# A sorted mixture of experts: each tile's scatter adds its rows to one scratch row per token, and the output is copied from there

## The chip, the cores and the metric

One core of a Trainium2 chip runs the whole program, launched once. The metric is the device time of that core in microseconds (us), lower is better. Three runs of the kernel before gave 378.79, 380.9 and 383.77 us; the median is 380.9 us.

## The reference, cut to what matters

Two decoder layers over x of shape (2, 512, 128), 1024 tokens in all. Each layer adds to x a self attention, a cross attention to a context of 77 rows and a mixture of experts. The change touches the last of these six stages alone, the mixture of the second layer, where every token goes to two of eight experts:

```python
confidences = sigmoid(einsum('bsh,eh->bse', x, conf_w) + conf_b)
bids = confidences * wealth
top_bids, selected_experts = top_k(bids, 2)
routing_weights = softmax(top_bids, axis=-1)
combine = sum(one_hot(selected_experts, 8) * routing_weights[..., None], axis=2)
def ffn(gw, uw, dw):                     # 128 -> 512 -> 128
    g = einsum('bsh,ih->bsi', x, gw); u = einsum('bsh,ih->bsi', x, uw)
    return einsum('bsi,hi->bsh', silu(g) * u, dw)
expert_out = vmap(ffn)(gate_w, up_w, down_w)
output = einsum('ebsh,bse->bsh', expert_out, combine)
x = x + output                           # here the x inside ffn is layernorm(x)
```

So a token's result is its x plus two expert rows, each weighted with its share.

## The kernel before

The program is written engine by engine, one block for each queue (SP, POOL, ACT, DVE, PE), and the order of the work is the order written there; semaphores tie the queues together. There is no scheduler. x stays on chip as four chunks of 128 tokens for each of the two batches, partition p of chunk c being token 128c + p.

The last stage computes only the chosen experts. The 1024 tokens give 2048 rows (token, choice). They are sorted by expert, each expert's rows are padded to whole tiles of 128, and this makes a fixed number of 23 tiles (TILES), 2944 slots, whatever the routing. The steps are:

1. DVE ranks the bids and finds each row's slot (L960 to L998). PE turns this with one-hot matrices (`place` and `mine`, L1434) into a table with one column per tile and one entry per slot; from it DVE makes `to_row`, where the slot's result goes, and `from_row`, which token it reads (L1005 to L1007). POOL makes `mine` (L461, L463). Meanwhile POOL writes the normalised tokens to the DRAM tensor `tokens` (L458) and waits for it (`d_tok`).
2. For each tile k, POOL gathers 128 rows of `tokens` into `xg` by an indirect DMA (L470), four tiles ahead. PE transposes the tile (L1450), ACT copies it to `xgT` (L600), PE does the first layer in 16 matmuls (L1460), ACT applies silu (L609), DVE multiplies (L1053), PE does the second layer in 8 matmuls (L1476), and DVE scales the result by the shares into `yt` (L1028). The PE order is: transpose k+1, first layer k, second layer k-1. DVE also copies the next tile's expert weights from `wall` to `wt` (L1021).
3. POOL scatters `yt` to the DRAM tensor `routed` by an indirect DMA (L479). `routed` has a row for each of the 2048 (token, choice) pairs and 128 spare rows for each tile, for padding slots. So no two writes ever name the same row, and nothing waits for a scatter but the reuse of its `yt` buffer (four of them, semaphores `d_y`) and the end.
4. When all 23 have landed, SP and ACT each read 256 KB twice from `routed` to `back` (L306), DVE adds the two halves to x for each batch (L1063, L1065), and SP and ACT write x to the output (L352, L617).

POOL's loop in the stage is strictly in turn: gather k+4, wait for tile k's `yt` (`t_ye`), scatter k. TensorE also runs filler matmuls of constants (`keep`, L1073) in places where it would otherwise be idle; none stands inside the tile loop.

Of the kernel before, what the change touches and what calls it, by code (L numbers as in the profile page):

```python
# [14 lines left out]
P = 128  # L15
D = 128
B, T = 2, 512
NC = T // P
# [15 lines left out]
F32 = mybir.dt.float32  # L34
# [3 lines left out]
ALU = mybir.AluOpType  # L38
# [22 lines left out]
NQ = B * NC  # L61
ROUTED = 2 * B * T
TILES = (ROUTED + E * (P - 1)) // P
GB, YB = 4, 4
# [19 lines left out]
def build(nc, d, out, stages=6):  # L84
    with ExitStack() as ctx:
        def sb(name, shape, dt=F32):
            return ctx.enter_context(nc.sbuf_tensor(name, shape, dt))

        def sem(name):
            return ctx.enter_context(nc.semaphore(name))  # L90

        def sems(name):
            return [sem(f"{name}{b}") for b in range(B)]
# [23 lines left out]
        tokens = nc.dram_tensor("tokens", (NQ * P, D), F32).ap()  # L117
        routed = nc.dram_tensor("routed", (ROUTED + TILES * P, D), F32).ap()

# [92 lines left out]
        yt = sb("yt", [P, YB, D])  # L212
        back = sb("back", [P, B, 2, NC, D])
        place = sb("place", [P, 2 * NQ, P], BF16)
# [26 lines left out]
        d_x = sems("d_x"); d_id = sem("d_id"); d_wa = sem("d_wa"); d_wr = sem("d_wr"); d_cst = sem("d_cst"); d_w = sem("d_w"); d_r = sem("d_r"); d_w12 = sem("d_w12"); d_out = sem("d_out")  # L241
        mask_ready = sem("mask_ready"); d_f = sem("d_f"); d_back = [sems(f"d_back{k}_") for k in range(2)]
        consts = sem("consts")
# [59 lines left out]

        def fetch_back(engine, b, k):
            at = (k * B + b) * T
            engine.dma_start(back[:, b, k], routed[at:at + T].rearrange("(p c) d -> p c d", c=NC)).then_inc(d_back[k][b], 16)  # L306

        @block.sync
        def _(sp):
# [32 lines left out]
            if stages > 5:  # L342
                sp.wait_ge(s_on[1], 1)
                for e in range(E):
                    sp.dma_start(wall[:, e, 0:2 * I1], d["fgu"][:, e]).then_inc(d_f, 16)
                    sp.dma_start(wall[:, e, 2 * I1:], d["fdn"][:, e]).then_inc(d_f, 16)
                for i in range(YB):
                    sp.wait_ge(d_y[i], 16 * ((TILES - 1 - i) // YB + 1))
                for b in both:
                    fetch_back(sp, b, 0)  # L350
            sp.wait_ge(x_ready[0], stages)
            sp.dma_start(out[0].rearrange("(c p) d -> p c d", p=P), x[:, 0]).then_inc(d_out, 16)  # L352
            sp.wait_ge(d_out, 16 * B)
# [3 lines left out]
        def _(pool):  # L357
# [93 lines left out]
            if stages > 5:  # L451
                for b in both:
                    rstds(5, b)
                for b in both:
                    pool.wait_ge(xn_ready[b], 6 * NC)
                pool.tensor_copy(earlier[:, :], C["earlier"])
                pool.tensor_copy(count[:, :], C["count"]).then_inc(v_ones, 1)
                pool.dma_start(tokens.rearrange("(b p c) d -> p b c d", p=P, c=NC), xn[:, :, :, :]).then_inc(d_tok, 16)  # L458
                pool.wait_ge(d_tok, 16)
# [15 lines left out]
                for k in range(TILES):  # L475
                    if k + GB < TILES:
                        fetch(k + GB)
                    pool.wait_ge(t_ye, k + 1)
                    pool.indirect_dma_start(routed[:, :], bass.IndirectOffsetOnAxis(ap=to_row[:, k:k + 1], axis=0),  # L479
                                            yt[:, k % YB], None).then_inc(d_y[k % YB], 16)  # L480


        @block.scalar
        def _(act):
# [97 lines left out]
            if stages > 5:  # L582
# [20 lines left out]
                for k in range(TILES):  # L603
# [6 lines left out]
                    if k == 0:  # L610
                        turned_tokens(1)
                for i in range(YB):
                    act.wait_ge(d_y[i], 16 * ((TILES - 1 - i) // YB + 1))
                for b in both:
                    fetch_back(act, b, 1)
                act.wait_ge(x_ready[1], stages)
                act.dma_start(out[1].rearrange("(c p) d -> p c d", p=P), x[:, 1]).then_inc(d_out, 16)  # L617


        @block.vector  # L620
        def _(dve):
# [310 lines left out]
            if stages > 5:  # L932
# [62 lines left out]
                link(dve.tensor_copy(inside[:, :], inside_i[:, :]))  # L995
                dve.tensor_tensor(off_tile[:, :], C["chunk"], tile_of[:, :], ALU.subtract)
                dve.tensor_tensor(off_lane[:, :], inside[:, :], C["lane"], ALU.subtract)
# [61 lines left out]
                shared(TILES - 1)  # L1059
                for b in both:  # L1060
                    xs = x[:, b]
                    dve.wait_ge(d_back[0][b], 16)
                    link(dve.tensor_tensor(xs, xs, back[:, b, 0], ALU.add))  # L1063
                    dve.wait_ge(d_back[1][b], 16)
                    dve.tensor_tensor(xs, xs, back[:, b, 1], ALU.add).then_inc(x_ready[b], 1)  # L1065


# [455 lines left out]
def constants():  # L1523
# [10 lines left out]
    j = np.arange(TILES)  # L1534
    spare = (ROUTED + P * j + p[:, None]).astype(np.float32)
    steps = np.tile((P * np.arange(E)).astype(np.float32), (P, 1))
    tiles = np.tile(j.astype(np.float32), (P, 1))
    quarter = P // NC
    chunk = (np.arange(2 * NQ) // NC * NC - 2 * NQ + p[:, None] // quarter).astype(np.float32)
    lane = (p[:, None] % quarter * NC + np.arange(2 * NQ) % NC).astype(np.float32)  # L1540
    down = np.tile((E - np.arange(E)).astype(np.float32), (P, 1))
# [48 lines left out]
```

## Time and profile before

| | |
|---|---|
| Median of 3 runs | 380.9 us (378.79 to 383.77) |
| The profiled execution: time | 379.94 us |
| The profiled execution: span, first to last instruction | 378.1 us |
| PE busy | 344.1 us, 91% |
| DVE busy | 271.9 us, 72% |
| ACT busy | 186.5 us, 49% |
| POOL busy | 151.7 us, 40% |
| Mean granted TensorE clock | 0.983 of full |
| DMA | 20.35 MB, mean 54 GB/s |
| L479 POOL scatters | 23, 22.7 us busy, mean 987 ns |
| L470 POOL gathers | 23, 24.8 us busy, mean 1080 ns |

The span is 1.84 us shorter than the execution's own time, which is 1.0 us below the median. A page of the profile gives averages over six unlike stages; what a change in the last one is worth has to be read from the stretch from 283 us on. The busy time of POOL for an indirect DMA is the time in which it writes the transfer's descriptors, not the time until the data are there: the latter is "DMA to landing", counted from the start of the POOL instruction. "issue" is time in which an engine waited for nothing that the profile shows, such as its own queue's handling of waits.

### The profile page before, as it was taken

To read this page: it belongs to the slowest core of one execution; us is meant where nothing else is said; L and a number is where in the kernel's file an instruction comes from. 1 tells how busy PE (TensorE), PEld (TensorE's weight loads), DVE (VectorE), ACT (ScalarE), POOL (GpSimd) and SP (SyncE) were. 2 spreads that over 40 slices of the span, in tenths; PEclk is the share of its full clock that TensorE was granted. 3 is DMA by queue.
4 is the path that set the end of the run, shared out by engine and by line. 5 is a ranking of instruction groups with operands and counts; after the bars stand their busy time and mean duration, and the time that the engine had idled before them with its cause. 6 is when DMAs were issued, how large, how long until landed. Compare 5 with 4: busy or idle time off the path is not lost. (4 is left out here: it accounts for less than half of the span.)

```text
span 378.1 us, 8390 instructions
## 1 busy us (share of the span) xinstructions
PE 344.1 (91%) x3119; PEld 269.4 (71%) x3129; DVE 271.9 (72%) x602; ACT 186.5 (49%) x484; POOL 151.7 (40%) x170
## 2 busy tenths in 40 slices
PE   8999789988999999999999999979898898999960
PEld 4586467765778856787788788755654698999950
DVE  4767789958745568888988988877768755555622
ACT  1460277740760047989989889961141232232310
POOL 5302999993000028960350000004132566677640
PEclk9999999989999999999999999999999999999995
DMA  6400000000000017561000000009801111111105
GB/s 213 177 3 0 2 0 3 2 2 2 1 0 2 2 32 162 134 137 42 2 2 3 2 2 3 2 3 320 347 2 56 36 35 44 46 42 50 49 29 166
DMA packets 10391, 20.35 MB, mean 54 GB/s; under 512 B 2192, under 2 KB 4752, under 8 KB 10224
## 3 DMA queue, kind: packets, MB, share of 16 engines
q1 hardware_dynamic: 7776, 15.08, 13.2%
q0 software_dynamic: 1616, 3.54, 3.0%
q10 hardware_dynamic: 960, 1.20, 0.9%
q8 instruction: 26, 0.43, 0.5%
q14 instruction: 13, 0.11, 0.1%
HBM read 12.54 MB, written 2.56 MB: 40 GB/s over the span
## 5 line engine op out<-in xcount | busy, mean ns | idle before, releaser
L557 ACT ACTIVATE probT<-ps,snm 128x512 f32<-128x512 f32 (+3 forms) x128 | 66.3, 529 | 10.1 <-DVE snm L873 9.8
L369 POOL TENSOR_SCALAR vare<-mv 128x4 f32<-128x4 f32 x12 | 2.8, 231 | 134.2 <-DVE mv L636 134.2
L873 DVE TENSOR_REDUCE snm<-ps 128x2 f32<-128x512 f32 (+2 forms) x64 | 51.3, 822 | 1.7
L1318 PE MATMUL ps<-khead,reps 96*128 96x368 f32 (+4 forms) x224 | 50.6, 325 | 1.9 <-DMA reps<-qlow 0.2
L1073 PE MATMUL ps<-steady 128*128 128x512 bf16 x178 | 44.5, 395 | 2.0 <-POOL steady L365 1.3
L1318 PEld LDWEIGHTS ps<-khead,reps 96*128 96x128 f32 x224 | 38.0, 195 | 10.8 <-ACT probT L557 5.6
L1460 PE MATMUL ps<-xgT,wt 128*128 128x128 f32 x368 | 45.0, 275 | 0.4 <-ACT xgT L600 0.4
L1339 PE MATMUL ps<-cst,probT 128*128 128x128 f32 x320 | 44.3, 276 | 1.0 <-DVE probT L883 0.4
L1460 PEld LDWEIGHTS ps<-xgT,wt 128*128 128x128 f32 x368 | 42.9, 192 | 0.6 <-ACT xgT L600 0.6
L440 POOL TENSOR_TENSOR khead<-kreps,cst 96x512 fp32r<-96x512 f32 x30 | 30.3, 1038 | 30.0 <-PE ps L1318 21.8
L490 ACT ACTIVATE xnT<-ps 128x512 f32<-128x512 f32 x12 | 7.2, 597 | 66.0 <-PE ps L1081 62.3
L1339 PEld LDWEIGHTS ps<-cst,probT 128*128 128x128 f32 x320 | 34.0, 141 | 2.1 <-DVE probT L883 0.7
L1053 DVE TENSOR_TENSOR fa<-sg,ps 128x512 f32<-128x512 f32 x23 | 15.8, 687 | 25.3 <-ACT sg L609 22.2
L1073 PEld LDWEIGHTS ps<-steady 128*128 128x128 bf16 x188 | 18.6, 102 | 21.0 <-issue 2.8
L870 DVE TENSOR_TENSOR ps<-ps,near 128x288 f32<-128x288 f32 (+1 forms) x48 | 26.4, 551 | 9.8 <-PE ps L1318 9.8
L479 POOL DMA_INDIRECT routed<-yt,to_row x23 | 22.7, 987 | 20.3 <-DVE yt L1028 19.7
L470 POOL DMA_INDIRECT xg<-tokens,from_row x23 | 24.8, 1080 | 10.1 <-issue 6.7
L600 ACT ACTIVATE xgT<-ps 128x128 f32<-128x128 f32 x23 | 6.4, 278 | 40.7 <-PE ps L1450 40.7
L557 ACT ACTIVATION_READ_ACCUMULATOR probT<-ps,snm 128x1 f32 x128 | 26.2, 205 | 0.0
L1476 PE MATMUL ps<-wall,fa 128*128 x184 | 24.5, 276 | 1.1 <-issue 1.1
L1323 PE MATMUL ps<-maskb 128*128 128x144 bf16 (+1 forms) x96 | 24.6, 256 | 0.0
L1476 PEld LDWEIGHTS ps<-wall,fa 128*128 128x128 f32 x184 | 22.4, 192 | 1.5 <-issue 1.5
(253 smaller groups left out, 682.7 us busy)
## 6 DMA issues: line engine op xcount, KB each, us to landing
wall<-in_fgu SPq DMA_DIRECT2D x8, 512.0 KB, 7.9
reps<-qhigh SPq DMA_DIRECT2D x16, 128.0 KB, 2.3
wall<-in_fdn SPq DMA_DIRECT2D x8, 256.0 KB, 8.3
w<-in_w SPq DMA_DIRECT2D x1, 1024.0 KB, 9.4
kreps<-xnTh SPq DMA_DIRECT2D x16, 64.0 KB, 2.0
reps<-qlow SPq DMA_DIRECT2D x8, 128.0 KB, 2.3
cst<-in_cst SPq DMA_DIRECT2D x1, 553.0 KB, 7.0
wts<-in_wts SPq DMA_DIRECT2D x1, 520.0 KB, 7.8
```

The costliest lines, as they stand in the source:

```text
L440: pool.tensor_tensor(khead[:, i], kreps[:, i // QH].bitcast(F32), C["rowhead"][0:KR, i % QH:i % QH + 1].broadcast_to([KR, T]), ALU.mult)\
L470: pool.indirect_dma_start(xg[:, k % GB], None, tokens[:, :], bass.IndirectOffsetOnAxis(ap=from_row[:, k:k + 1], axis=0)).then_inc(d_g[k % ...
L479: pool.indirect_dma_start(routed[:, :], bass.IndirectOffsetOnAxis(ap=to_row[:, k:k + 1], axis=0), yt[:, k % YB], None).then_inc(d_y[k % YB ...
L557: last = act.activation(sprob[:, par, j, at:at + w], ps[:, 2 * par + j, at:at + w], ACT.Exp, bias=snm[:, par, m + j:m + j + 1], accum_out= ...
L870: link(dve.tensor_tensor(two[:, :, at:at + w], two[:, :, at:at + w], near[:, 0:w].unsqueeze(1).broadcast_to([P, 2, w]), ALU.mult))
L873: last = dve.tensor_reduce(snm[:, par, m:m + 2], two[:, :, at:at + w], AX.X, ALU.max, negate=True)
L1073: pe.matmul(dst, steady[:, 0:P], steady[:, :], start=True, stop=True)
L1318: return pe.matmul(dst[:, to:to + k1 - k0], reps[:, b, pair // 2, v, c * P:(c + 1) * P], khead[:, i_, k0:k1], **flags)
L1323: pe.matmul(dst[:, at:at + w], identb, maskb[:, 0:w], start=True, stop=False)
L1339: last = pe.transpose(ps[:, 4 + m % 3, i * P:(i + 1) * P], sprob[:, par, j, i * P:(i + 1) * P], ident)
L1460: last = pe.matmul(ps[:, 2 * (k % 2) + half, i * P:(i + 1) * P], wt[:, k % 2, at:at + P], xgT[:, k % 2], start=True, stop=True)
L1476: last = pe.matmul(ps[:, 4 + k % 2, 0:D], fa[:, k % 2, i], wall[:, bass.ds(e, 1), at:at + D].rearrange("p e n -> p (e n)"), start=(i == 0) ...
```

## The change

There is one scratch DRAM tensor `summed` with one row for each token (1024) and 128 spare rows which all tiles share, instead of `routed`. Before the tiles, SP writes x (the residual) into it, and any finite data into the spare rows. Each tile's scatter adds its rows to the rows it names (`compute_op=ALU.add` on the indirect DMA) instead of overwriting. Since a token is named in two tiles and the spare rows in all, POOL waits before scatter k for scatter k-1 to have landed. The output is then copied from `summed` by one DRAM to DRAM transfer for each batch, from SP and ACT; the reads to `back`, the four additions on DVE and the writes from x are gone. Three things follow: a slot's token number is now 128c + p rather than 4p + c, so `tokens` is written in pieces of 512 bytes (one row) rather than 2 KB (four rows); the offset in `off_tile` becomes a constant, copied by POOL, and its DVE subtraction goes; the table `spare` names the same 128 rows for each tile.

```diff
--- before.py
+++ after.py
@@ -115,7 +115,7 @@
         steady = sb("steady", [P, 512], BF16)
         ps = ctx.enter_context(nc.psum_tensor("ps", [P, 2 * NC, 512], F32))
         tokens = nc.dram_tensor("tokens", (NQ * P, D), F32).ap()
-        routed = nc.dram_tensor("routed", (ROUTED + TILES * P, D), F32).ap()
+        summed = nc.dram_tensor("summed", (NQ * P + P, D), F32).ap()
 
         W = {n: wts[:, a:b] for n, (a, b) in W_AT.items()}
         R = {n: rows[:, a:b] for n, (a, b) in R_AT.items()}
@@ -210,7 +210,6 @@
         sg = sb("sg", [P, 2, NI * P])
         fa = sb("fa", [P, 2, NI, P])
         yt = sb("yt", [P, YB, D])
-        back = sb("back", [P, B, 2, NC, D])
         place = sb("place", [P, 2 * NQ, P], BF16)
         where = sb("where", [P, 2 * NQ, TILES], BF16)
         mine = sb("mine", [P, 2 * NQ, 2, TILES], BF16)
@@ -239,7 +238,7 @@
 
 
         d_x = sems("d_x"); d_id = sem("d_id"); d_wa = sem("d_wa"); d_wr = sem("d_wr"); d_cst = sem("d_cst"); d_w = sem("d_w"); d_r = sem("d_r"); d_w12 = sem("d_w12"); d_out = sem("d_out")
-        mask_ready = sem("mask_ready"); d_f = sem("d_f"); d_back = [sems(f"d_back{k}_") for k in range(2)]
+        mask_ready = sem("mask_ready"); d_f = sem("d_f"); d_sum = sem("d_sum")
         consts = sem("consts")
         steady_ready = sem("steady_ready")
         v_ones = sem("v_ones")
@@ -301,9 +300,10 @@
             return pe.matmul(dst, ll, rh, start=False, stop=stop)
 
 
-        def fetch_back(engine, b, k):
-            at = (k * B + b) * T
-            engine.dma_start(back[:, b, k], routed[at:at + T].rearrange("(p c) d -> p c d", c=NC)).then_inc(d_back[k][b], 16)
+        def write_out(engine, b):
+            for i in range(YB):
+                engine.wait_ge(d_y[i], 16 * ((TILES - 1 - i) // YB + 1))
+            engine.dma_start(out[b], summed[b * T:(b + 1) * T]).then_inc(d_out, 16)
 
         @block.sync
         def _(sp):
@@ -344,12 +344,11 @@
                 for e in range(E):
                     sp.dma_start(wall[:, e, 0:2 * I1], d["fgu"][:, e]).then_inc(d_f, 16)
                     sp.dma_start(wall[:, e, 2 * I1:], d["fdn"][:, e]).then_inc(d_f, 16)
-                for i in range(YB):
-                    sp.wait_ge(d_y[i], 16 * ((TILES - 1 - i) // YB + 1))
-                for b in both:
-                    fetch_back(sp, b, 0)
-            sp.wait_ge(x_ready[0], stages)
-            sp.dma_start(out[0].rearrange("(c p) d -> p c d", p=P), x[:, 0]).then_inc(d_out, 16)
+                for b in both:
+                    sp.wait_ge(x_ready[b], stages - 1)
+                    sp.dma_start(summed[b * T:(b + 1) * T].rearrange("(c p) d -> p c d", p=P), x[:, b]).then_inc(d_sum, 16)
+                sp.dma_start(summed[NQ * P:], x[:, 0, 0]).then_inc(d_sum, 16)
+                write_out(sp, 0)
             sp.wait_ge(d_out, 16 * B)
 
 
@@ -454,8 +453,9 @@
                 for b in both:
                     pool.wait_ge(xn_ready[b], 6 * NC)
                 pool.tensor_copy(earlier[:, :], C["earlier"])
+                pool.tensor_copy(off_tile[:, :], C["chunk"])
                 pool.tensor_copy(count[:, :], C["count"]).then_inc(v_ones, 1)
-                pool.dma_start(tokens.rearrange("(b p c) d -> p b c d", p=P, c=NC), xn[:, :, :, :]).then_inc(d_tok, 16)
+                pool.dma_start(tokens.rearrange("(b c p) d -> p b c d", p=P, c=NC), xn[:, :, :, :]).then_inc(d_tok, 16)
                 pool.wait_ge(d_tok, 16)
                 pool.wait_ge(f_where, after("f_where"))
                 pool.tensor_tensor(mine[:, :, 0], where[:, :, :], off_tile[:, :].unsqueeze(2).broadcast_to([P, 2 * NQ, TILES]),
@@ -476,8 +476,12 @@
                     if k + GB < TILES:
                         fetch(k + GB)
                     pool.wait_ge(t_ye, k + 1)
-                    pool.indirect_dma_start(routed[:, :], bass.IndirectOffsetOnAxis(ap=to_row[:, k:k + 1], axis=0),
-                                            yt[:, k % YB], None).then_inc(d_y[k % YB], 16)
+                    if k:
+                        pool.wait_ge(d_y[(k - 1) % YB], 16 * ((k - 1) // YB + 1))
+                    else:
+                        pool.wait_ge(d_sum, 16 * (B + 1))
+                    pool.indirect_dma_start(summed[:, :], bass.IndirectOffsetOnAxis(ap=to_row[:, k:k + 1], axis=0),
+                                            yt[:, k % YB], None, compute_op=ALU.add).then_inc(d_y[k % YB], 16)
 
 
         @block.scalar
@@ -609,12 +613,7 @@
                     act.activation(sg[:, k % 2], ps[:, 2 * (k % 2)], ACT.Silu).then_inc(t_s, 1)
                     if k == 0:
                         turned_tokens(1)
-                for i in range(YB):
-                    act.wait_ge(d_y[i], 16 * ((TILES - 1 - i) // YB + 1))
-                for b in both:
-                    fetch_back(act, b, 1)
-                act.wait_ge(x_ready[1], stages)
-                act.dma_start(out[1].rearrange("(c p) d -> p c d", p=P), x[:, 1]).then_inc(d_out, 16)
+                write_out(act, 1)
 
 
         @block.vector
@@ -993,7 +992,6 @@
                 link(dve.tensor_scalar(inside_i[:, :], sorted_i[:, :], P - 1, None, ALU.bitwise_and))
                 dve.tensor_copy(tile_of[:, :], tile_i[:, :])
                 link(dve.tensor_copy(inside[:, :], inside_i[:, :]))
-                dve.tensor_tensor(off_tile[:, :], C["chunk"], tile_of[:, :], ALU.subtract)
                 dve.tensor_tensor(off_lane[:, :], inside[:, :], C["lane"], ALU.subtract)
                 dve.tensor_tensor(where[:, :, :], over_tiles(tile_of[:, :]), over_tokens(C["tiles"]), ALU.is_equal).then_inc(f_where, 1)
                 dve.wait_ge(f_where, after("f_where"))
@@ -1057,13 +1055,6 @@
                     if k:
                         shared(k - 1)
                 shared(TILES - 1)
-                for b in both:
-                    xs = x[:, b]
-                    dve.wait_ge(d_back[0][b], 16)
-                    link(dve.tensor_tensor(xs, xs, back[:, b, 0], ALU.add))
-                    dve.wait_ge(d_back[1][b], 16)
-                    dve.tensor_tensor(xs, xs, back[:, b, 1], ALU.add).then_inc(x_ready[b], 1)
-
 
         @block.tensor
         def _(pe):
@@ -1532,12 +1523,11 @@
     earlier = (p[:, None] < p).astype(np.float32)
     count = np.tile(p.astype(np.float32), (P, 1))
     j = np.arange(TILES)
-    spare = (ROUTED + P * j + p[:, None]).astype(np.float32)
+    spare = np.tile((NQ * P + p[:, None]).astype(np.float32), (1, TILES))
     steps = np.tile((P * np.arange(E)).astype(np.float32), (P, 1))
     tiles = np.tile(j.astype(np.float32), (P, 1))
-    quarter = P // NC
-    chunk = (np.arange(2 * NQ) // NC * NC - 2 * NQ + p[:, None] // quarter).astype(np.float32)
-    lane = (p[:, None] % quarter * NC + np.arange(2 * NQ) % NC).astype(np.float32)
+    chunk = np.tile((np.arange(2 * NQ) % NQ - NQ).astype(np.float32), (P, 1))
+    lane = np.tile(p[:, None].astype(np.float32), (1, 2 * NQ))
     down = np.tile((E - np.arange(E)).astype(np.float32), (P, 1))
     rowhead = (p[:, None] // HD % QH == np.arange(QH)).astype(np.float32)
     return np.ascontiguousarray(np.concatenate(
```

On POOL, at the start of the last stage, the rows before were these (`xg` are gathers, `routed` the scatters; in brackets what a row waits for):

```order
L456 CAST earlier<-cst 128x128 [waits xn_ready1,xn_ready0]
L457 CAST count<-cst 128x128
L458 DMA tokens<-xn 128x2x512
L461 TENSOR_TENSOR mine<-where,off_tile 128x16x23 [waits f_dve,d_tok]
L463 TENSOR_TENSOR mine<-where,off_lane 128x16x23
L470 DMA xg<-tokens,from_row 128x128 [waits f_dve]
L470 DMA xg<-tokens,from_row 128x128 x3
L470 DMA xg<-tokens,from_row 128x128 [waits t_t]
L479 DMA routed<-yt,to_row 4992x128 [waits t_ye]
```

After the change the same place of POOL's queue reads:

```order
L455 CAST earlier<-cst 128x128 [waits xn_ready1,xn_ready0]
L456 CAST off_tile<-cst 128x16
L457 CAST count<-cst 128x128
L458 DMA tokens<-xn 128x8x128
L461 TENSOR_TENSOR mine<-where,off_tile 128x16x23 [waits f_dve,d_tok]
L463 TENSOR_TENSOR mine<-where,off_lane 128x16x23
L470 DMA xg<-tokens,from_row 128x128 [waits f_dve]
L470 DMA xg<-tokens,from_row 128x128 x3
L470 DMA xg<-tokens,from_row 128x128 [waits t_t]
L483 DMA summed<-yt,to_row 1152x128 [waits d_sum,t_ye]
L470 DMA xg<-tokens,from_row 128x128 [waits t_t]
L483 DMA summed<-yt,to_row 1152x128 [waits d_y0,t_ye]
```

One short copy has come in, the write of `tokens` has another shape, and each scatter has a second wait: the first for the initial contents, every later one for the scatter ahead of it. The gathers keep their places between the scatters.

At the end of SP's queue the rows before were (`wall` is the last of the expert weights):

```order
L346 DMA wall<-in_fdn 128x512
L306 DMA back<-routed 128x512 [waits d_y2,d_y3,d_y1,d_y0]
L306 DMA back<-routed 128x512
L352 DMA out_x<-x 128x4x128 [waits x_ready0]
L85 UNCONDITIONAL_BRANCH [waits d_out]
```

and with the change:

```order
L346 DMA wall<-in_fdn 128x512
L349 DMA summed<-x 128x4x128 [waits x_ready0]
L349 DMA summed<-x 128x4x128 [waits x_ready1]
L350 DMA summed<-x 128x128
L306 DMA out_x<-summed 16x4096 [waits d_y2,d_y3,d_y1,d_y0]
L85 UNCONDITIONAL_BRANCH [waits d_out]
```

Three writes stand behind the weights, and of the three transfers after the last scatter one is left, in 16 pieces of 16 KB. ACT's queue ends in the same way, with one copy for the other batch; DVE's ends with the last `yt`.

## Rows read from the trace of the kernel before

**Rows 1.** Windows: time, busy PE, PEld, DVE, ACT, POOL, clock, DMA share, GB/s

```profile
342.00:368.00 26.00, 23.26 (x207) 22.88 (x205) 12.71 (x25) 6.72 (x15) 15.39 (x16) 1.00 0.13 39
```

**Rows 2.** Chain of waits that ended last, 340 to 378 us: start, duration, what

```profile
364.51 0.27 issue
...
366.61 2.25 DMA routed<-yt,to_row
...
369.00 3.62 DMA back<-routed
...
372.64 0.70 DVE x L1063
...
374.70 0.69 DVE x L1065
```

**Rows 3.** Waits, window 292 to 369 us: in total, times, longest

```profile
PEld ps L1450 <- DMA xg<-tokens,from_row: 2.9, 5, 1.2
```

**Rows 4.** Timeline, one tile: start, duration, engine, line, tiles; idle before in brackets

```profile
355.80 1.95 PE L1460 MATMUL ps<-xgT,wt 128*128 128x128 f32 x16
...
357.04 0.99 POOL L479 DMA_INDIRECT routed<-yt,to_row  x1 [0.42 <-DVE yt L1028]
...
357.58 1.06 PE L1476 MATMUL ps<-wall,fa 128*128 x8
```

**Rows 5.** Timeline of POOL, the last scatters but one

```profile
359.84 0.99 POOL L479 DMA_INDIRECT routed<-yt,to_row  x1 [1.80 <-DVE yt L1028]
362.09 0.97 POOL L479 DMA_INDIRECT routed<-yt,to_row  x1 [1.27 <-DVE yt L1028]
364.77 0.97 POOL L479 DMA_INDIRECT routed<-yt,to_row  x1 [1.71 <-DVE yt L1028]
```

**Rows 6.** Line L479, all scatters: duration min/median/max ns, first and last start

```profile
L479 POOL DMA_INDIRECT routed<-yt,to_row x23: 971/988/1002, 303.8 to 366.6; - x23
...
DMA to landing us min/median/max: 2.2/2.3/3.5
```

**Rows 7.** Line L470, all gathers, the same columns

```profile
L470 POOL DMA_INDIRECT xg<-tokens,from_row x23: 944/1072/1447, 293.0 to 355.6; - x23
...
DMA to landing us min/median/max: 2.4/2.6/4.2
```

**Rows 8.** DMA view, window 366.6 to 369 us in 40 slices of 0.06 us

```profile
GB/s 0 0 0 0 0 0 0 0 0 0 0 0 0 0 0 0 0 0 0 0 0 0 0 0 0 0 546 410 137 0 0 0 0 0 0 0 0 0 0 0
```

**Rows 9.** DMA view, window 368.8 to 378.1 us in 40 slices of 0.23 us

```profile
GB/s 0 0 0 0 9 97 35 176 150 264 379 388 405 405 397 423 396 396 335 194 53 9 0 0 0 0 48 297 288 295 196 2 104 299 293 288 143 0 0 0
```

**Rows 10.** All instructions of the tile back: its four reads, least, median, longest landing

```profile
DMA to landing us min/median/max: 3.6/4.2/4.8
```

**Rows 11.** DMA issues: KB each, median us from issue to landing

```profile
tokens<-xn POOLq DMA_DIRECT2D x1, 512.0 KB, 3.5
...
out_x<-x ACTq DMA_DIRECT2D x1, 256.0 KB, 2.3
```

**Rows 12.** Timeline, the routing ahead of the tiles

```profile
274.55 0.66 DVE L648 TENSOR_TENSOR x<-ps,xb 128x512 f32<-128x512 f32 x1
...
283.62 0.99 POOL L458 DMA_DIRECT2D tokens<-xn  x1
...
288.01 3.84 DVE L1002 TENSOR_SCALAR place<-count,inside 128x128 bf16<-128x128 bf16 x16
288.13 0.80 POOL L461 TENSOR_TENSOR mine<-where,off_tile 128x368 bf16<-128x368 bf16 x1 [3.52 <-DVE where L998]
...
289.74 2.36 PE L1434 MATMUL ps<-mine,place 128*128 128x46 bf16 x16 [1.12 <-DVE place L1002]
```

**Rows 13.** Timeline of PE in an earlier stage, around its longest idle time

```profile
73.72 1.97 PE L1180 MATMUL ps<-cst,prob 128*77 128x128 f32 x16
...
78.40 3.62 PE L1180 MATMUL ps<-cst,prob 128*77 128x128 f32 x16 [1.70 <-ACT prob L517]
```

**Rows 14.** Windows, the same stretch, columns as in rows 1

```profile
76.00:80.00 4.00, 2.30 (x36) 2.03 (x25) 2.49 (x3) 2.25 (x3) 3.63 (x5) 0.80 0.01 4
```

## The prediction, made before the change was run

> **What bounds the kernel now.** I read the windows by stage first. In the tile loop PE is busy for 23.26 of 26 us at full clock, the other engines are far below [rows 1]: PE sets the pace. The timeline of one tile shows 16 and 8 matmuls in turn, and a scatter at 357.04 and the next at 359.84, so 2.80 us a tile [rows 4, 5]. From the first scatter, 303.8, to the last, 366.6 [rows 6], there are 22 steps of 2.86 us on average. Late gathers cost PE 2.9 us over the whole loop [rows 3].
>
> The chain of waits then gives the tail: the last scatter starts at 366.61 and lands 2.25 us later, at 368.86; the reads of `back` start at 369.00 and the first is used after 3.62 us; four additions take from 372.64 to 375.39 [rows 2]; the last output write, issued then, lands after 2.3 us [rows 11] at 377.7, and the span ends at 378.1, 0.4 us later. So 9.2 us lie between the last scatter's landing and the end, and nothing else runs in them.
>
> What matters most for the change is how long one scatter takes, from the start of its POOL instruction to its landing; I call this L. It is 2.3 us in the median [rows 6]. The view of the DMA engines splits it: for the last scatter, data move in three slices, from 368.16 to 368.34, so 1.55 us pass before (0.97 of them descriptors being written by POOL), 0.2 in the transfer, 0.5 until it counts as landed [rows 8].
>
> **What goes: the tail.** Instead of 9.2 us there is one wait, one DRAM to DRAM copy of 256 KB on each of two queues, and the end. 0.14 us from landing to issue stays (368.86 to 369.00). No row shows such a copy. Bounds: 2.3 us, a 256 KB write from on-chip memory [rows 11], and 4.8 us, the slowest of the four reads of `back` [rows 10]. The nearest row is the latter: also large pieces from DRAM, but 1 MB at once. At its 400 GB/s [rows 9] half the bytes take 1.3 us less, and 4.8 less 1.3 is 3.5; the shorter pipe for the lone copy makes it 3.3. So the tail is 0.14 + 3.3 + 0.4 = 3.8 us: 5.4 us less.
>
> **What is added: a chain of scatters.** Scatter k now waits until scatter k-1 has landed. The wait stands in POOL's queue with the gather of five tiles on behind it. From the end of what it waits for to the start of a scatter 0.27 us pass (364.51 to 364.77 [rows 2]). So two scatters are never closer than L + 0.27. The gather between them (1.07 us of POOL [rows 7]) lies inside that time. While L + 0.27 is below 2.8 us, PE still paces the loop; above, the chain does, and each 0.1 us of L costs 2.2 us, once more at the landing, 2.3 in all.
>
> Even at the plain L of 2.25 the end changes a little. The last scatters are 2.25, 2.68 and 1.84 us apart (359.84, 362.09, 364.77, 366.61 [rows 2, 5]); at least 2.52 apart they end at 367.4, 0.8 later.
>
> **L of an adding scatter** is in no row. It reads the row of `yt` and the old row in DRAM, adds, and writes. Lower bound: 2.25 us, the plain scatter. Upper: descriptors as now, then a gather's part behind them and then a scatter's, in series: 0.97 + 1.5 (2.6 less 1.07 [rows 7]) + 1.3 = 3.8; with descriptors half as long again, 4.3. I take 3.25: the plain 2.25, plus 0.5 for descriptors that name three places instead of two, 0.3 for a source in DRAM (the difference of the medians of gather and scatter [rows 6, 7]), 0.2 for moving twice the data [rows 8]. By kind it is nearest to a gather, 2.6, with a DRAM write behind it; the slowest gather (4.2) says that DRAM reads at times take longer.
>
> The plain scatter's fixed cost swamps its data. The Trainium skill, "DMA: Bandwidth & Descriptors", section "Anatomy of one DMA — SWDGE (gpsimd) path", gives about 2.0 us fixed and the bytes at 436 GB/s for each; the trace's 2.25 agrees, and by that rule an adding scatter would cost next to nothing more and the kernel would be faster: that is rival A below. Against it, "Collectives: The Full Stack", section "The bandwidth ceiling: the fold count and why AG ≠ RS ≠ AR", says that an addition in a DMA needs two source reads, queued on one ring, and so halves the rate; by that alone the 0.2 us of data become 0.4.
>
> With L = 3.25 the step is 3.52 us. The last scatter starts at 303.8 + 22 × 3.52 = 381.2, lands at 384.5, and the span ends at 388.3. That is 10.2 above 378.1. The breakeven follows from 303.8 + 22 (L + 0.27) + L + 3.8 = 378.1: L = 2.81 us. The price is not paid by PE's work, which only spreads out.
>
> **The small edits together: nothing.** The first write of x to `summed` stands on SP behind the weight loads; x is final at 275.21 [rows 12], the first scatter at 303.8, and 256 KB in the same pieces land in 2.3 us [rows 11]; cover 28 us. If it were gone, the first scatter would wait. `tokens` in 512-byte pieces: it lands at 287.1 and is used at 288.13 [rows 11, 12]. By rate (some 290 GB/s for such pieces of the output, some 400 for 2 KB [rows 9]) it lands 0.5 later, hidden. If POOL's 0.99 us for it grew fourfold with the pieces it would land 3 us later, at 290.6 with the rate left out; the matmuls that need `mine` are paced by `place` until 291.85 anyway [rows 12], so at most some 2.5 us, more likely 1, would show. The other bound is a gain of nothing. I take 0. The copy of `off_tile` on POOL lies ahead of that write, and the DVE subtraction which goes is a few tenths at most. Later gathers: each has three steps until its use, so with the longer step 2 us more; the stalls of rows 3 can only shrink.
>
> **Rivals.**
> *A. The adding scatter costs like a plain one.* L = 2.45 (data doubled only); the step of 2.72 is below PE's. The last four scatters are spread to 368.0, landing 370.5, end 374.3: 3.8 us less, 376.1 us. With L = 2.25 it is 375.3, and with the shortest copy as well 374.3. For it: 1.25 of the 2.25 us are waiting, which two reads can share. Against: someone must write the third address. The point from which it decides is L below 2.81; up to 3.14 the time is still within 2% (23 × 0.33 = 7.6 more).
> *B. The reads and writes are in series,* or each row is handled alone: L = 3.8, step 4.07, end 303.8 + 89.5 + 3.8 + 3.8 = 400.9, time 402.7 us. With L = 4.3 it is 414.
> *C. The clock falls.* PE now idles some 0.8 us in each tile. In an earlier stage a fall came after 1.70 us of idle time: granted clock 0.80 over the window from 76 to 80 us, and the same 16 matmuls took 3.62 us for 1.97, 1.84 times as long [rows 13, 14], that is TensorE at 1.2 instead of 2.4 GHz. If all tiles ran so, a tile would take 5.1 us and the kernel about 425 us. Against: the gaps are half as long, and PE works over three quarters of the time.
> *D. The tail does not shrink*, the copy taking 4.8 us: 1.5 us on top of any case.
>
> **How the numbers follow.** The profiled execution took 379.94 us for 378.1, so the forecast is 379.94 + 10.2 = 390.1, say 390 us; against the median, 380.9, 1.0 above that execution, this is 2.4% slower. L is the whole uncertainty. Chances: the forecast's case, L from 3.0 to 3.8, 0.50, its own range 384 to 403; rival A (L below 2.81) 0.28, 374 to 380; between them 0.10, 380 to 384; rival B beyond 3.8 us 0.08; rival C 0.04. D is inside each. The range of 8 in 10 leaves out the fastest corner of A and the upper part of B with C: 375 to 406. A difference of 2% is about what a measurement of this kernel can tell from none. Slower by more than that is L over 3.14: four fifths of the forecast's case, B and C, 0.52. Faster by over 2%, below 373.3, would need more than the whole of the tail's gain at a free addition, 374.3: 0.04, for what I have not seen. Within 2%: 0.44.
>
> **What would show it.** Landing of the scatters: 3.25 us, POOL busy for one 1.3 to 1.5 us instead of 0.99. The starts of the scatters 3.5 us apart, each released by the landing of the one before; under rival A released by `yt` as now, except at the end. PE's waits for gathers, and its idle time of 0.8 us a tile, at granted clock 1.00. From the last landing to the end 3.8 us with only the two copies in it. `tokens` landing before 289 us, and the first scatter still near 303.8. I am wrong if L is below 2.8 (the sign turns), if the clock falls, or if the copies take as long as the two rounds of transfers that they replace.

## The result

The changed kernel takes 408.13 us in the median of 4 runs (406.07 to 409.09), the kernel before 381.62 us in 4 (378.79 to 383.77): the ratio is 1.0716, with a 95% interval of 1.0663 to 1.077. It is 7% slower. The forecast was slower, 390 us, with a range of 375 to 406: the sign was right, the size was not, and the time lies above the range. Some executions of these kernels have a lower granted clock and take over 1.5% longer than the same kernel's fastest; medians here are of all executions, ratios and intervals of the others alone.

| | before | after |
|---|---|---|
| Profiled execution: time, span | 379.94, 378.1 us | 407.56, 405.7 us |
| First scatter starts | 303.79 us | 304.76 us |
| Last scatter starts | 366.61 us | 398.37 us |
| Mean step between scatters | 2.86 us | 4.25 us |
| Last landing to the end | 9.2 us | 4.2 us |

The scatter's line in the changed kernel answers to [rows 6]. Columns: durations least, median and greatest in ns, first and last start:

```profile
L483 POOL DMA_INDIRECT summed<-yt,to_row x23: 1552/1594/2095, 304.8 to 398.4; - x23
...
DMA to landing us min/median/max: 3.2/3.3/4.6
```

An adding scatter keeps POOL for 1.59 us instead of 0.99 and lands after 3.3 us instead of 2.3. So the L of the prediction, 3.25, was almost exactly met in the median. The mean of the first 22 landings, from each scatter's start to its landing in the trace, is higher: 3.48. The chain of waits at the end of the loop, which answers to [rows 2], shows what was not met (start, duration, what):

```profile
386.61 3.24 DMA summed<-yt,to_row
389.85 0.02 issue
389.87 0.02 POOLq L480
389.89 0.69 issue
390.58 3.16 DMA summed<-yt,to_row
393.74 0.02 issue
393.76 0.02 POOLq L480
393.78 0.69 issue
394.47 3.17 DMA summed<-yt,to_row
```

The start at 390.58 follows the landing of the scatter ahead by 0.73 us: 0.02, then the wait of L480 as an entry of its own on POOL's queue, then 0.69. The step there is 3.9 us, not 3.52. Further up it is 0.77, and landings are at times late; in these rows of the same chain the scatter of 347.56 takes 4.57 us instead of 3.3, and the next starts 0.77 after its landing, at 352.91:

```profile
347.56 4.57 DMA summed<-yt,to_row
352.14 0.02 issue
352.16 0.02 POOLq L480
352.18 0.73 issue
352.91 1.59 POOL summed L483
```

This holds for all 22 steps: set beside the landings in the trace, 18 scatters start 0.77 us after the landing ahead, the last three 0.73, and the one at 373.92 after 1.08. The views put some of these starts down to `yt` (of the last stretch the one at 386.61, 0.28 us after a `yt`), but that `yt` belongs to the next tile; from the fourth scatter on, a scatter's own `yt` was ready at least 3.5 us before its start.

So the mean step is 3.48 + 0.77 = 4.25 us.

The copies at the end land 3.0 and 3.6 us after their issue (forecast 3.3):

```profile
out_x<-summed SPq DMA_DIRECT2D x1, 256.0 KB, 3.0
out_x<-summed ACTq DMA_DIRECT2D x1, 256.0 KB, 3.6
```

The windows of the tile loop, with the columns of [rows 1]:

```profile
342.00:368.00 26.00, 17.66 (x149) 16.52 (x148) 9.54 (x18) 5.24 (x12) 16.37 (x13) 1.00 0.23 32
368.00:398.00 30.00, 16.83 (x141) 15.69 (x139) 9.13 (x17) 4.09 (x9) 14.83 (x11) 0.94 0.21 26
```

PE is busy for 17.66 of 26 us where it was busy for 23.26, no engine is near its limit, and the rest is waiting. The span grew by 27.6 us: 1.0 before the first scatter (POOL's casts ahead of the write of `tokens` were already 1.0 us late, at 284.04 instead of 283.07 us, so this is from ahead of the change), 30.8 in the 22 steps (93.6 against 62.8), 0.9 at the last landing, less 5.1 in the tail.

### The profile page after: what moved, and what is told of

Read it like the earlier page. It is cut to its first block and busy times, and to the rows that moved or that the text cites. A ratio compares the mean times of both kernels' runs of the same rounds, so it can differ in the third digit from the quotient of the medians.

```text
span 405.7 us, 8406 instructions
## 1 busy us (share of the span) xinstructions
PE 347.5 (86%) x3119; PEld 270.6 (67%) x3129; DVE 269.0 (66%) x597; ACT 186.6 (46%) x484; POOL 166.3 (41%) x171
## 5 line engine op out<-in xcount | busy, mean ns | idle before, releaser
L483 POOL DMA_INDIRECT summed<-yt,to_row x23 | 38.2, 1660 | 37.2 <-DMA summed<-yt,to_row 22.6
L470 POOL DMA_INDIRECT xg<-tokens,from_row x23 | 23.9, 1037 | 10.1 <-issue 6.4
L1441 PE MATMUL ps<-cst,xg 128*128 128x128 f32 x23 | 7.3, 317 | 22.3 <-DMA xg<-tokens,from_row 22.1
```

Of the source, the lines that this page charges most:

```text
L470: pool.indirect_dma_start(xg[:, k % GB], None, tokens[:, :], bass.IndirectOffsetOnAxis(ap=from_row[:, k:k + 1], axis=0)).then_inc(d_g[k % ...
L483: pool.indirect_dma_start(summed[:, :], bass.IndirectOffsetOnAxis(ap=to_row[:, k:k + 1], axis=0), yt[:, k % YB], None, compute_op=ALU.add) ...
```

## The experiments

Ratios are to the kernel before in the same series, with the 95% interval.

**1. The chain without the addition, and the chain with plain scatters and the old tail.** First the changed kernel with the addition left out; each scatter overwrites:

```diff
-                                            yt[:, k % YB], None, compute_op=ALU.add).then_inc(d_y[k % YB], 16)
+                                            yt[:, k % YB], None).then_inc(d_y[k % YB], 16)
```

> The changed kernel with the addition left out (each scatter overwrites its rows of the one scratch tensor, so the output is not the sum), the wait for the scatter ahead kept. Theory: landing 2.3 us, step 3.0 us, 66 us for 22 steps, then the short tail: 304.8 + 66 + 2.3 + 4.2 = 377.3, time about 379 us, so 29 us less than the change and about 1% less than before. Descriptor writing back at 0.99 us. Rival, the wait itself is what costs most: over 390 us.

Measured: 386.27 us, ratio 1.0161 (1.0127 to 1.0195), 7 us more than forecast. So the addition makes up 22 of the change's 27 us, given the chain; but with plain scatters the chain still costs more than the short tail gives. Then the kernel before with the chain alone:

```diff
                     pool.wait_ge(t_ye, k + 1)
+                    if k:
+                        pool.wait_ge(d_y[(k - 1) % YB], 16 * ((k - 1) // YB + 1))
```

> The kernel before with one edit: plain scatter k also waits until scatter k-1 has landed. Theory (the step of the chain is landing time L plus about 0.7 us from a landing to the next start): 2.3 + 0.7 = 3.0 us a step instead of 2.86, 22 steps, so the last scatter starts near 369.8 and the span ends near 381, some 3 us later than before, time about 384 us (0.8% slower). Rival, the release takes 0.27 us as after yt: 2.57 us a step, hidden behind PE, only the last scatters 0.8 us later, about 382. Rival, the wait is harmless and the adding alone slows the loop: as before.

Measured: 390.16 us, ratio 1.0288 (1.0229 to 1.0348), 6 us more than forecast. The steps show the arithmetic: the commonest are 3.02 to 3.04 us, the forecast 2.3 + 0.7. But the mean is 3.25, with single steps of 4.61, 3.78 and 3.85, and for these my theory had no term. The difference of the two kernels is the worth of the short tail: 390.16 - 386.27 = 3.9 us in times, 5.1 in the profiles of before and after.

**2. The addition without the chain.** The kernel before, each row still named once, and the tensor filled with zeros in advance by writes on SP (left out here) that count up `d_sum`:

```diff
+                    if k == 0:
+                        pool.wait_ge(d_sum, 16 * len(range(0, ROUTED + TILES * P, T)))
                     pool.indirect_dma_start(routed[:, :], bass.IndirectOffsetOnAxis(ap=to_row[:, k:k + 1], axis=0),
-                                            yt[:, k % YB], None).then_inc(d_y[k % YB], 16)
+                                            yt[:, k % YB], None, compute_op=ALU.add).then_inc(d_y[k % YB], 16)
```

> The kernel before with an adding scatter instead of a plain one, each row of the scratch tensor still named once (it is filled with zeros beforehand by ten transfers on SP), no wait between scatters. Theory of the chain: landing still 3.3 us, but nobody waits for it, so most of the 27 us are not there. What stays is POOL: 1.59 + 0.30 + 0.99 + 0.30 = 3.18 us for a scatter and a gather, above PE's 2.8, so 22 x 3.18 = 70 us, last start near 374, end near 387, time about 389 us (2% slower). Rival, adding transfers get in each other's or the gathers' way on the DMA engines: 400 us and more without any wait.

Measured: 389.24 us, ratio 1.0241 (1.0206 to 1.0276). Landing 3.3 us as in the change, yet 19 us faster: nobody waits for it. The timeline of POOL shows the bound that replaces it (start, duration; idle before in brackets):

```profile
340.67 1.68 POOL L487 DMA_INDIRECT routed<-yt,to_row  x1 [0.30 <-issue]
342.64 0.99 POOL L476 DMA_INDIRECT xg<-tokens,from_row  x1 [0.30 <-issue]
343.94 1.59 POOL L487 DMA_INDIRECT routed<-yt,to_row  x1 [0.30 <-issue]
```

In most steps POOL does not wait for `yt` here: a step is 1.68 + 0.30 + 0.99 + 0.30 = 3.27 us of descriptor writing. The 18 steps with a gather in them take 3.4 us on average; the last four, which have none and are paced by `yt`, 2.0 to 2.8. Mean over all steps, 3.21.

The same with the sum kept in two scratch tensors, by the parity of the tile, so that scatter k waits only for scatter k-2, and the two added on DVE at the end (the main part of the edit; the filling of the second tensor, the reads at the end and the earlier order of `tokens` are left out here):

```diff
-                    if k:
-                        pool.wait_ge(d_y[(k - 1) % YB], 16 * ((k - 1) // YB + 1))
-                    else:
-                        pool.wait_ge(d_sum, 16 * (B + 1))
-                    pool.indirect_dma_start(summed[:, :], bass.IndirectOffsetOnAxis(ap=to_row[:, k:k + 1], axis=0),
+                    if k > 1:
+                        pool.wait_ge(d_y[(k - 2) % YB], 16 * ((k - 2) // YB + 1))
+                    elif k == 0:
+                        pool.wait_ge(d_sum, 16 * (2 * B + 2))
+                    pool.indirect_dma_start(sums[k % 2][:, :], bass.IndirectOffsetOnAxis(ap=to_row[:, k:k + 1], axis=0),
                                             yt[:, k % YB], None, compute_op=ALU.add).then_inc(d_y[k % YB], 16)
```

> Adding scatters into two scratch tensors by the tile's parity (one starts as x, one as zeros), scatter k waits only for scatter k-2; the end reads both back, one addition for each batch on DVE, and writes x. Theory of the chain: two landings may overlap, (3.3 + 0.7) / 2 = 2.0 us a step, so it no longer binds; what binds is POOL's own 3.18 us a tile. Last start near 374.5, then 3.3 + 8.3: span 386, time about 388 us, 20 us less than the change, 2% slower than before. Rival, not the chain but adding transfers as such: over 400 us.

Measured: 389.22 us, ratio 1.0278 (1.0197 to 1.0359); mean step 3.21, again 3.4 with a gather and 1.9 to 2.8 without. As forecast: with two landings in flight the chain no longer binds and POOL's own work does.

**3. What stands between a landing and the next start.** The changed kernel with the two waits in the other order:

```diff
-                    pool.wait_ge(t_ye, k + 1)
                     if k:
                         pool.wait_ge(d_y[(k - 1) % YB], 16 * ((k - 1) // YB + 1))
                     else:
                         pool.wait_ge(d_sum, 16 * (B + 1))
+                    pool.wait_ge(t_ye, k + 1)
```

> The changed kernel with POOL's two waits before a scatter in the other order: first for the landing of the scatter ahead, then for yt. Theory, the 0.7 us from landing to start come from a wait that stands as an instruction of its own in front of the transfer's: with the late wait earlier in the queue or joined to the transfer the release changes; if it falls to 0.27, 22 x 0.43 = 9.5 us less, 398.5 us. Rival, the 0.7 us belong to the kind of event (a transfer's landing): nothing changes, 408 us.

Measured: 394.65 us, ratio 1.0353 (1.0308 to 1.0397), 13.5 us less than the change and 4 less than forecast. Two lines in another order halve the loss. Its chain of waits:

```profile
334.73 3.38 DMA summed<-yt,to_row
338.12 0.27 issue
338.38 3.40 DMA summed<-yt,to_row
341.78 0.27 issue
342.05 3.33 DMA summed<-yt,to_row
```

The next start follows a landing by 0.27 us in all 22 steps, and the mean step is 3.65. Of the 13.4 us by which the steps shrink, 22 × 0.50 = 11 are the release; the rest is that the landings took 3.38 us on average in this profile instead of 3.48. A second way to the same place: the wait for `yt` ahead of the gather, so that the landing's wait stands alone before the scatter.

```diff
                     if k + GB < TILES:
+                        pool.wait_ge(t_ye, k + 1)
                         fetch(k + GB)
-                    pool.wait_ge(t_ye, k + 1)
+                    else:
+                        pool.wait_ge(t_ye, k + 1)
```

> The changed kernel with the wait for yt moved ahead of the gather that stands before each scatter, so that only the wait for the scatter ahead stands right before the transfer. If the 0.7 us come from two waits in a row with the late one second, the release falls to 0.27 and the step to 3.6: 394 to 396 us, as with the swapped waits. If they come from a landing as the last event before a transfer: 408 us.

Measured: 398.32 us, ratio 1.0434 (1.0369 to 1.0499), 2 us above the forecast. From a landing to the next start 0.27 us pass in the first 18 steps, and most of them take 3.5 to 3.9 us. For the last scatters, which have no gather between the two waits, so that these stand in a row again with the landing second, the chain reads:

```profile
377.12 3.18 DMA summed<-yt,to_row
380.30 0.02 issue
380.32 0.02 POOLq L482
380.34 0.69 issue
381.03 3.21 DMA summed<-yt,to_row
```

So in one and the same kernel both prices appear: a late wait that is the second of two in a row costs 0.73 to 0.77 us, and 0.27 alone or first. That the kind of event does not matter is seen where `yt` is the late one and stands second, as in two rows of the last kernel of section 4, a chain of plain scatters with the waits swapped:

```profile
307.68 0.34 DVE L1030 TENSOR_SCALAR yt<-ps,share 128x128 f32<-128x128 f32 x1
...
308.80 1.00 POOL L481 DMA_INDIRECT routed<-yt,to_row  x1 [1.67 <-DVE yt L1030]
```

The scatter ahead had landed at 307.12, `yt` was ready at 308.02, and the start follows 0.78 us later, where the kernel before took 0.28. Why the queue behaves so, no run shows.

With plain scatters and the old tail:

```diff
+                    if k:
+                        pool.wait_ge(d_y[(k - 1) % YB], 16 * ((k - 1) // YB + 1))
                     pool.wait_ge(t_ye, k + 1)
```

> The kernel before with the wait for the scatter ahead, this time as the first of the two waits, yt second. If the order of the waits made the 0.7 us from landing to start: released in 0.27, 2.3 + 0.27 = 2.57 us a step, below PE's 2.8, so nearly hidden: 381 to 383 us, against the 390 of the same chain with the waits the other way round. If a chained plain scatter costs for another reason (later gathers), 388 to 390.

Measured: 386.06 us, ratio 1.0112 (1.0038 to 1.0185): 4 us less than with the waits the other way round, but 4 more than expected. The mean step is 3.02 where 2.8 would do; the last are 2.52 and 2.50, the 2.23 to 2.25 of a landing and 0.27; the long ones are 3.96, 3.42 and 4.02. Where `yt` comes last, it now stands second and costs 0.78 us. PE waits for gathers:

```profile
PEld ps L1452 <- DMA xg<-tokens,from_row: 4.1, 7, 1.3
```

**4. Gathers: effect or cause?** The changed kernel has PE waiting for gathers all through the loop:

```profile
PEld ps L1441 <- DMA xg<-tokens,from_row: 26.0, 18, 2.6
```

That might be read as the cause. The test is more buffers, eight instead of four:

```diff
-GB, YB = 4, 4
+GB, YB = 8, 4
```

> The changed kernel with its gathers eight tiles ahead instead of four. Theory: the scatters' chain sets the pace, PE's 22 us of waits for gathers are only where the chain shows on PE; the steps stay 4.2 us, time 407 to 408. Rival, the late gathers are a cause of their own: PE's waits vanish and the time falls by 5 us or more.

Measured: 408.62 us, ratio 1.0711 (1.0647 to 1.0775). The waits of PE go, from 26.0 to 0.5 us, and the time does not move: the stalls were where the chain showed on PE. Every start still follows the landing ahead, by 0.73 to 0.77 us but for one of 1.08. The loop is 1.5 us shorter in this profile (92.1 against 93.6), as the mean landing is 3.42 instead of 3.48, and the first scatter is 2.8 us later, of which 1.6 come after the casts that open the stage, where four more gathers stand ahead of it. What PE now waits for comes through DVE, from the landings:

```profile
DVE yt L1026 <- DMA summed<-yt,to_row: 37.5, 14, 3.9
PEld ps L1441 <- DMA xg<-tokens,from_row: 0.5, 1, 0.5
```

In the kernel before, gathers are another matter. Six ahead instead of four:

> The kernel before with its gathers six tiles ahead instead of four (six buffers). PE waits some 3 to 4 us in the loop for late gathers, and the steps between scatters are 2.86 us on average where PE needs 2.79. If those stalls go: 22 x 0.07 = 1.5 to 3 us less, 378 to 379 us, under 1% faster. If the gathers are late because POOL issues them late behind a scatter, whatever their number, the same as before.

Measured: 379.12 us (12 runs) against 381.07 (17), ratio 0.9912 (0.9874 to 0.995): faster by 0.9% by the ratio, 0.5% by the medians, the one version here below both kernels. Its profile has no wait of PE for a gather left, where [rows 3] has 2.9 us, and most of the steps are 2.77 to 2.81. The same with the chain of plain scatters, waits swapped:

```diff
-GB, YB = 4, 4
+GB, YB = 6, 4
```

> The kernel before with the chain of plain scatters, waits swapped, and the gathers six tiles ahead. The chained plain scatters with swapped waits took 386 us, not 382, and the steps that were long (3.4 to 4.0 us) came with gathers that landed late. If the lost 4 us are late gathers for which four tiles ahead leave no slack, the steps fall to 2.8 us and the time to 380 to 382 us. If the chain costs by itself (a slow landing now and then delays all that follow), it stays at 385 to 386.

Measured: 380.8 us, ratio 1.001 (0.9964 to 1.0056), mean step 2.82, no wait of PE for a gather. So a chain of plain scatters, released in 0.27 us and with room for the gathers, takes no longer than the kernel before. With four ahead, a scatter that is held holds the gather behind it in POOL's queue, and PE feels it. That this is the whole of the 4 us is not shown. By the ratios six ahead gain 1.0% with the chain and 0.9% without it, so the chain itself costs about 1% with either number; by the profiles the 22 steps shrink by 4.2 us with the chain (66.4 to 62.1) and by 2.5 without (62.8 to 60.3).

**5. What an adding scatter pays for.** The changed kernel with half the rows of each tile scattered, the other half of the mixture left out:

```diff
-                    pool.indirect_dma_start(summed[:, :], bass.IndirectOffsetOnAxis(ap=to_row[:, k:k + 1], axis=0),
-                                            yt[:, k % YB], None, compute_op=ALU.add)
+                    pool.indirect_dma_start(summed[:, :], bass.IndirectOffsetOnAxis(ap=to_row[0:P // 2, k:k + 1], axis=0),
+                                            yt[0:P // 2, k % YB], None, compute_op=ALU.add)
```

> The changed kernel with scatters of 64 of the 128 rows of each tile (the other half of the mixture is left out), 512 bytes each. If the number of rows makes the price: descriptor writing falls from 1.59 to 0.9 to 1.2 us and landing from 3.3 to 2.6 to 2.9, 22 steps of 3.5 instead of 4.2, about 393 us. If the price is fixed for a transfer: as the change, 408.

Measured: 398.34 us, ratio 1.05 (1.0412 to 1.0588), between the two forecasts.

```profile
L483 POOL DMA_INDIRECT summed<-yt,to_row x23: 1402/1452/1947, 303.3 to 388.6; - x23
...
DMA to landing us min/median/max: 2.8/3.1/3.5
```

Half the rows save only 0.14 us of 1.59 for POOL and 0.2 of 3.3 in the median landing. In the mean landing it is more, 3.10 instead of 3.48, and 22 × 0.38 = 8.4 us are most of what this version gains. So most of a landing is fixed for the transfer. Whether most of the 1.0 us that the adding costs on top is fixed too, these runs do not show, as no plain scatter of 64 rows was run. With 64 of the 128 columns, to a narrower tensor, the output without the mixture (the edit's other lines fill `thin` and wait for it):

```diff
+                    pool.indirect_dma_start(thin[:, :], bass.IndirectOffsetOnAxis(ap=to_row[:, k:k + 1], axis=0),
+                                            yt[:, k % YB, 0:D // 2], None, compute_op=ALU.add)
```

> The changed kernel with scatters of 64 of the 128 columns, to a narrower scratch tensor (so the output lacks the mixture), 128 rows of 256 bytes. If the number of rows makes the price: descriptors still 1.59 us, landing 3.2 to 3.3, time 405 to 408. If the bytes make it: landing near 2.8, 395 us.

Measured: 402.81 us, ratio 1.0618 (1.0528 to 1.0707), again between the two forecasts. The descriptor time is 1.59 us as before, the landing 3.2: half the bytes save 0.1 us. The view of the DMA engines in the changed kernel, 386.6 to 390 us in slices of 0.085 us, answers to [rows 8]:

```profile
GB/s 0 0 0 0 0 0 0 0 0 0 0 0 0 0 0 0 0 0 0 0 0 0 0 0 0 48 42 60 102 151 151 109 91 18 0 0 0 0 0 0
DMA packets 144, 0.07 MB, mean 19 GB/s; under 512 B 16, under 2 KB 144, under 8 KB 144
```

The packets start from 388.73 to 389.49, nine slices at 151 GB/s at most, where the plain scatter had three at up to 546 (the view counts a packet's bytes in the slice in which it starts); there are 144 packets for 0.07 MB, 128 of them as small as one row, where POOL's queue in the kernel before moved everything in 1616 packets: 144 for `tokens`, so (1616 - 144) / 46 = 32 for each scatter or gather. From the start of the first packet to the end of the last, the trace has 0.70 to 0.75 us in the last four adding scatters and 0.33 to 0.34 in two of the last plain ones. So the 1.0 us on top of the plain landing is 0.6 before the first packet, as much as the descriptor writing grew, and 0.4 of a longer transfer. The number of packets does not explain the latter alone: with 64 rows there are 80, and the same stretch is 0.51 to 0.71 us.

## Why the prediction was wrong in size

By its own steps:

- **The tail: right.** Forecast 3.8 us after the last landing, measured 4.2 (401.5 to 405.7), 5.1 us less than before.
- **L of an adding scatter: right in the median**, 3.3 for 3.25, its parts nearly so: descriptors 0.6 (forecast 0.5), and 0.4 for the longer transfer where I had 0.3 for a DRAM source and 0.2 for the doubled data. Which of the two it is, no run shows. Rival A, a free addition, fell. The rule of the Trainium skill beside it, "DMA: Bandwidth & Descriptors", section "Anatomy of one DMA — SWDGE (gpsimd) path", about 2.0 us fixed and the bytes at 436 GB/s, held for the plain scatter (2.3) and not for the adding one: 3.3 for the same bytes. The other rule, of the Trainium skill's "Collectives: The Full Stack", section "The bandwidth ceiling: the fold count and why AG ≠ RS ≠ AR", that an addition needs two source reads and so halves the rate, fits the length of the transfer: 0.70 to 0.75 us where the plain one has 0.33. That two reads are the reason, the trace does not show.
- **From a landing to the next start: this step failed.** The prediction took 0.27 us from the start after `yt` [rows 2], one wait before one transfer. The change has two waits before it, and the one that comes late stands second: 0.77 us. Over 22 steps, 0.50 more each is 11 of the 17.4 us by which the span missed its forecast of 388.3. The swapped waits confirm it: the release is back at 0.27, and the time 13.5 us less.
- **One L for all steps: this term was too small.** In a chain the mean counts, and no slow landing is hidden. The mean landing was 3.48, against 3.25 assumed: 22 × 0.23 = 5 us. The steps of 5.20 and 5.35 us alone hold 2.4 above the common 4.05 us. [Rows 6] had shown it, a longest landing of 3.5 for a median of 2.3, and I read only the median. What makes single landings late stays open. With the 1.0 us late start and 0.4 in the tail the 17.4 are complete.
- **Rival B: near in time, and not what happened.** The measured time lies between its 402.7 and 414 us, but it needed a landing of 3.8 to 4.3. The landing was 3.3 in the median; the late release and the few slow landings together make a step of 4.25, close to B's 4.07 by coincidence.
- **The small edits at no cost: right, with less room than thought.** `tokens` took 1.18 us of POOL and landed after 4.1 us (before: 3.5), at 288.8, and `mine` started at 289.10 after its input from DVE. (The prediction's bound of 290.6 has the 0.5 us of the rate in it, which it says to leave out; without it the bound is 290.1.) The first scatter came 1.0 us later, as everything did from 284 us on.
- **PE's work is only spread out: right.** It waits for gathers 26.0 us where I expected fewer stalls; the sentence that the later gathers would shrink them was wrong, but the eight buffers show that these waits are not a cause.
- **The clock, rival C: it came, and did not matter.** With eight buffers PE works in bursts, and in that run the last loop window reads:

```profile
368.00:398.00 30.00, 8.86 (x64) 7.90 (x62) 4.17 (x9) 1.47 (x3) 11.41 (x8) 0.66 0.18 16
```

A granted clock of 0.66 on average, partly at TensorE's 1.2 GHz, and the time the same as at 0.94: PE had time to spare.

The range missed because its upper end came mostly from L, and for one landing at a time; the release time was treated as known, and so was the mean.

## What to carry to other kernels

A wait for the transfer ahead turns a throughput into a chain: its step is the whole landing time plus the release, the mean and not the median, and each of its parts counts as often as the loop turns. Measure the release for the very form of waits that the new code has, and put the wait that comes last in time first in the queue: here that was worth 13 us in 27. An adding scatter costs POOL and the landing more than a plain one (0.6 and 1.0 us here), and halving its rows or columns gave back only 0.1 to 0.4 us, so a short tail which is paid once (5 us) has to be set against 23 of them. And before believing a "waits for X" row, give X more room and see whether the time moves: in the changed kernel it did not, in the kernel before it gave 0.9%.

## What was unexpected about the hardware

- Two waits in a row before an indirect DMA on POOL: 0.73 to 0.78 us from the late event, be it a landing or `yt`, to the start when its wait is second, 0.27 when it is first or alone.
- An adding scatter of 128 rows of 512 bytes: 1.59 us of POOL, 144 packets and 3.3 us to land, against 0.99, 32 packets and 2.3 plain; 64 rows still 1.45 and 3.1, rows of 256 bytes 1.59 and 3.2.
- Landings of up to 4.6 us for a median of 3.3, two above 4 us in 23. Both steps above 5 us had a packet of the instruction queue in their stretch, but so had steps of usual length; the cause stays open.
